# Issuing the stack pieces of Q's and K's high parts behind ScalarE's copies

### Which function is being tuned?

```python
h = jnp.maximum(_layernorm(x, axis=-1), 0.0)
q, k, v = split_heads(h @ Wq.T), split_heads(h @ Wk.T), split_heads(h @ Wv.T)
a = jnp.einsum('bhnd,bhmd->bhnm', q, k) * 512 ** -0.5 + 2 * adj
p = softmax(a);  x = x + merge_heads(jnp.einsum('bhnm,bhmd->bhnd', p, v)) @ Wo.T
h = jnp.maximum(_layernorm(x, axis=-1), 0.0)
x = x + relu(batchnorm(adj @ (h @ expert_w[top1])))
```

### Which lines change?

Token K waits for the four high parts first, issues the four pieces that hold Q_hi over K_hi, and then waits for the four low parts and issues the other eight. The wait for the stack's old contents moves ahead with the first four. ScalarE's pieces in the first pair stay behind the low parts.

```diff
-    def stack_pieces(g, rows):
-
-        for s, (a, b) in enumerate(((Q_HI, K_HI), (Q_LO, K_HI), (Q_HI, K_LO))):
+    def stack_pieces(g, rows, parts=(0, 1, 2)):
+
+        for s in parts:
+            a, b = ((Q_HI, K_HI), (Q_LO, K_HI), (Q_HI, K_LO))[s]
             for r in rows:
...
                 elif token == "K":
+                    rows = range(R // 2 if isinstance(j, int) and j == 0 and g == 0 else R)
+                    wait(sp, qk_hi_ready, 4 * (j + 1))
+                    wait(sp, scored, STEPS * (j - 1) + C * (g + 1))
+                    for dst, src in stack_pieces(g, rows, (0,)):
+                        sp.dma_start(dst, src).then_inc(stacked[g], 16)
                     wait(sp, qk_split, 4 * (j + 1))
-                    wait(sp, scored, STEPS * (j - 1) + C * (g + 1))
-                    first = isinstance(j, int) and j == 0 and g == 0
-                    for dst, src in stack_pieces(g, range(R // 2 if first else R)):
+                    for dst, src in stack_pieces(g, rows, (1, 2)):
                         sp.dma_start(dst, src).then_inc(stacked[g], 16)
```

### What did one profiled run look like?

One profiled execution on the slowest core, in us unless ns is written; L12 is line 12 of the kernel. 1 busy time (PEld: TensorE's weight loads), 2 busy tenths in 40 slices (PEclk: granted clock), 3 DMA queues, 4 the chain that ended last, 5 costly groups with the idle time before them and its releaser, 6 DMA issues.

```text
span 1426.3 us, 38122 instructions
## 1 busy us (share of the span) xinstructions
PE 1380.2 (97%) x11138; PEld 1227.8 (86%) x11139; DVE 1122.9 (79%) x2697; ACT 1003.5 (70%) x3153; POOL 445.5 (31%) x532
## 2 busy tenths in 40 slices
PE   7899999999999999999999999999979999999987
PEld 7788999999999999999989999999968888888865
DVE  5677888888888888888888888888788777776776
ACT  4667777777777777777777777777786656665487
POOL 0232333332333333233333323233334445444100
PEclk9899999999999999999999999999979999999999
DMA  5955665556666665555666665555644432222997
GB/s 183 251 148 148 155 164 148 136 136 149 156 157 156 156 161 150 138 136 147 156 157 156 156 160 152 140 136 145 178 110 147 159 118 85 90 76 84 322 405 293
DMA packets 141992, 228.26 MB, mean 160 GB/s; under 512 B 18548, under 2 KB 34932, under 8 KB 141940
## 3 DMA queue, kind: packets, MB, share of 16 engines
q1 hardware_dynamic: 133540, 211.12, 54.2%
q10 hardware_dynamic: 8400, 16.52, 3.1%
HBM read 88.10 MB, written 38.80 MB: 89 GB/s over the span
## 4 chain that ended last, share of the span: by engine, by line
PE 87%; DVE 3%; ACT 2%; issue 2%; SPq 2%; ACTq 1%; DMA 1%; DVEq 0%; POOL 0%; POOLq 0%
PE bank L51 48%; PE out_ps L51 12%; PE probT_ps L473 9%; PE scores_ps L470 5%; PE o_ps L492 4%; PE z_even_ps L1026 2%; PE z_odd_ps L1026 2%; PE bank L533 2%; SPq L286 2%; ACT sums L865 1%; DMA stack<-qk 1%; ACTq L632 1%; PE out_ps L1098 1%; PE router_ps L1036 1%; DVE logits L401 1%
## 5 line engine op out<-in xcount | busy, mean ns | idle before, releaser
L51 PE MATMUL bank<-w_hi 128*128 128x256 f32 (+1 forms) x2560 | 564.3, 313 | 2.2 <-DVE w_hi L450 2.2
L342 ACT ACTIVATE prob<-logits,neg_max 128x128 f32<-128x128 f32 x1024 | 400.5, 395 | 144.8 <-DVE neg_max L406 143.3
L302 POOL TENSOR_TENSOR prob<-prob,norm 128x512 f32<-128x512 f32 x256 | 266.8, 1042 | 720.0 <-DVE norm L417 720.0
L51 PEld LDWEIGHTS bank<-w_hi 128*128 128x128 f32 x2560 | 419.6, 193 | 34.7 <-issue 13.8
L51 PE MATMUL bank<-w_hi,w_lo 128*128 128x256 f32 x1024 | 291.4, 285 | 0.0
L401 DVE SCALAR_TENSOR_TENSOR logits<-scores_ps,adj 128x512 f32<-128x512 f32 x256 | 176.8, 690 | 91.1 <-PE scores_ps L470 84.3
L470 PE MATMUL scores_ps<-stack 96*128 96x128 f32 x1024 | 211.0, 293 | 18.3 <-DMA stack<-qk 8.4
L470 PEld LDWEIGHTS scores_ps<-stack 96*128 96x128 f32 x1024 | 200.8, 207 | 32.1 <-issue 17.5
L473 PE MATMUL probT_ps<-ident,prob 128*128 128x128 f32 x1016 | 223.6, 295 | 0.0
L51 PEld LDWEIGHTS bank<-w_hi,w_lo 128*128 128x128 f32 x1024 | 197.8, 193 | 0.0
L342 ACT ACTIVATION_READ_ACCUMULATOR prob<-logits,neg_max 128x1 f32 x1024 | 195.7, 191 | 0.0
(11 more groups left out here) (149 smaller groups left out, 2327.2 us busy)
## 6 DMA issues: line engine op xcount, KB each, us to landing
stack<-qk SPq DMA_DIRECT2D x762, 128.0 KB, 2.3
x_in<-in_x SPq DMA_DIRECT2D x32, 512.0 KB, 3.5
x_res<-in_x SPq DMA_DIRECT2D x64, 256.0 KB, 2.9
x_dram<-x_res SPq DMA_DIRECT2D x64, 256.0 KB, 2.8
x_in<-x_dram SPq DMA_DIRECT2D x32, 512.0 KB, 3.6
y<-outs ACTq DMA_DIRECT2D x15, 1024.0 KB, 10.9
out_dram<-outs SPq DMA_DIRECT2D x20, 256.0 KB, 2.1
outs<-out_dram SPq DMA_DIRECT2D x5, 1024.0 KB, 10.4
```

Of the source, the lines that this page charges most:

```text
L51: last = nc.tensor.matmul(out, a, b, start=(n == 0), stop=(n == len(terms) - 1))
L302: nc.gpsimd.tensor_tensor(prob[:, slot], prob[:, slot], norm[:, slot].unsqueeze(2).to_broadcast([N, R, N]), ALU.mult).then_inc(normed, 1)
L342: last = nc.scalar.activation(prob[:, slot, r], logits[:, slot, r], ACT.Exp, bias=neg_max[:, slot, r:r + 1], accum_out=row_sum[:, slot, r: ...
```

### How fast was the old version?

| what | before |
|---|---|
| time, median of 3 runs | 1417.8 us (1416.02 to 1418.52) |
| profiled execution: time, span | 1428.02 us, 1426.3 us |
| TensorE matmuls busy | 1380.2 us (97%) |
| VectorE / ScalarE / GpSimd busy | 1122.9 / 1003.5 / 445.5 us |
| stack pieces issued by SyncE | 762 of 128 KB, median 2.3 us to landing |
| TensorE idle ahead of score matmuls, all causes | 18.3 us, of it 8.4 until a stack piece landed |
| chain that ended last: TensorE, issue of stack pieces, their landing | 87%, 2%, 1% |

### What was expected?

The prediction took TensorE to bound the loop. About 2 us from early waits and 3.4 us from the steady loop made 5.4 us, discounted to 4.6, giving 1413.2 us with a range of 1409.8 to 1416.8.

### Did it help?

About level: a run takes 0.37% less time than it did.

The change makes the kernel faster: 1412.66 us (median of 5 runs, 1411.57 to 1414.24) against 1417.82 us (5 runs, 1416.02 to 1420.46), a ratio of 0.9963 with a 95% interval of 0.9952 to 0.9975. That is 5.2 us, by the interval 3.5 to 6.8.

A forecast was written before the change was run, and what follows sets the result against it.

The forecast's parts named there:

- main mechanism: SyncE's twelve stack pieces: four go right behind ScalarE's copy, so the whole train should end about 0.65 us earlier.
- Two terms for the start-up: Early TensorE waits for pieces: nothing counted for the first pair, 0.65 us for each of three others, about 2 us together.
- The loop has no margin, though no wait is recorded: Steady loop, I0's start: released late by the last piece's landing; likely, about 0.12 us in some 28 pairs, 3.4 us.
- Train earlier by 0.65 us, its issue unchanged: SyncE's queue: four early pieces keep it busy about 2.6 us, past the 0.69 us subtraction; train ends about 0.65 us earlier.
- The second graph's pieces only move in the queue: Train of K1' on SyncE's queue: its parts are long made, so only its place in the queue moves.
- The first pair gains nothing: First pair's 5.0 us wait hangs on ScalarE's half of the pieces, which does not move; nothing counted.
- The next three pairs gain 0.65 us each: The other three early TensorE waits, 3.4 us in total, should each shrink by 0.65, about 2 us together.
- The start-up's sum: Four early waits of 8.4 us: nothing from the first, about 2 us together from the other three.
- The way to a slower end: Extra SyncE waits and reads beside the subtraction land the last piece 0.1 us later per pair: 1421 us; slower 0.07.

### Why was the prediction right, and where a step was off?

The forecast was 1413.2 us with a range of 1409.8 to 1416.8, faster; measured were 1412.66 against 1417.82. The direction, the size and the main mechanism held. Two terms for the start-up did not.

**Main cause.** Each pair's first score step waited for the last of twelve stack transfers, and that train of transfers started only after VectorE's last subtraction. With the four pieces that need no low part sent right behind ScalarE's copy of the high part, the whole train runs 0.7 us earlier, and TensorE meets its operands ready. In the loop a pair takes 32.007 us instead of 32.126; with the new order in the loop alone (from the fourth of 32 pairs on) the kernel took 1413.4 us against 1417.16, so the loop carries the larger share of 5.2 us.

**The loop has no margin, though no wait is recorded.** The prediction read it from two matmuls standing 0.22 us apart where others stood 0.10 and called it likely, not sure, 0.12 us a pair. It is right: the spacing is now 0.09, a pair is 0.119 us shorter, and 28 pairs make 3.3 us against 3.4 forecast. That the landing is the cause is shown by delay: with the train 0.51 us later a pair took 0.508 us more and the kernel 1430.87 us against 1417.49. Of the 0.7 us by which the train is now earlier the loop can use only 0.12, since TensorE's own work fills the rest: I0, a pair's first score step, now starts 1.0 to 1.1 us behind the landing of its last piece, where it was 0.32 to 0.37. Two readings on the way were off without harm. The prediction saw no pause for a piece from the fourth pair on, but the fourth has one of 1.2 us, which its own sum counts; from the fifth on there is none. And it took the 2.2 us from the last issue's end to I0 for the time a piece needs to land; the landing took some 1.85 us of them, the rest stands behind it.

**Train earlier by 0.65 us, its issue unchanged.** Right, a little more: the first issue stands 0.09 us instead of 0.81 us after the start of VectorE's subtraction, and twelve pieces still take 7.7 us.

**The second graph's pieces only move in the queue.** Right for the time: with that train put back by one extra transfer of 0.64 us, a pair still took 32.007 us and the kernel 1412.6 us. Not foreseen was that it has a second deadline: held back by 3.3 us against the score step, it made ScalarE's next Q copy, which overwrites what it reads, wait up to 1.7 us, and the kernel took 1431.8 us against 1417.49.

**The first pair gains nothing.** This step failed. The prediction argued that half of its pieces are ScalarE's, which do not move. ScalarE issues them at the same pace, but the last landed sooner: 4.7 to 4.9 us after its issue in four traces with the new order in the first pair, against 5.3 to 5.8 us in three with the old, and TensorE's wait for it is 4.2 to 4.4 us instead of 4.7 to 5.0, about 0.5 us less. What differs ahead of it is that SyncE now starts on its own pieces 1.5 us before ScalarE (27.39 against 28.87), where with the old order it started 0.2 to 0.6 us before (29.37 against 29.53 in the kernel before). What the prediction left out is that both trains share the DMA engines. The Trainium skill, page "DMA: Bandwidth & Descriptors", section "Issuing engines are not separate DMA queues", says that transfers started by ScalarE and SyncE run on the same 16 DMA engines and interleave. The trace of the kernel before agrees: with both at work in the first pair, SyncE's pieces took 5.4 us to land and ScalarE's 4.7 (medians), where the median over the whole run is 2.3. That this sharing is why the last landing moved is inferred, not isolated by a run; SyncE goes on with the second graph's pieces in both orders, so the engines are not simply left freer.

**The next three pairs gain 0.65 us each.** Mis-sized. The second pair's gain is not clear of the scatter between traces; into the third and fourth pairs it is 0.7 to 1.6 us each (32.0 to 32.3 us from one first score step to the next, against 33.0 to 33.6). More than the earlier start comes in there: with the old order the first graph's trains of these two pairs took 8.6 to 9.3 us instead of the loop's 7.7, with the new order 7.7 to 9.0. The longer ones hold single issues of up to 2.0 us instead of 0.60, each beside a packet on the DMA queue that the profile calls instruction. In two of the traces with the new order the fourth pair's packet stands ahead of the train (with the whole change at 120.65, the train starting at 122.12); what put it there, and how much of the gain that is, was not tried.

**The start-up's sum.** The prediction counted 2.0 us; with the new order in the first three pairs alone the kernel took 1414.98 us against 1417.16, 2.2 us, with an interval that reaches zero. That the two agree is in part luck: the run holds the first pair's gain, which the prediction put at nothing, and not the fourth's, which it counted.

**The way to a slower end.** The reads beside the subtraction cost nothing that the trace shows: it takes 0.69 us as before. The extra waits cost SyncE nothing that shows either, since the train still takes 7.7 us in the loop.

### What carries over to other kernels?

A list of waits that is empty does not mean that there is margin: look at the first weight load and the spacing of the first matmuls behind a semaphore, and compare them with a step that waits for nothing. When a train of transfers is limited by its issue, let the pieces that are ready go first; here four pieces, 2.5 us of issue, covered a subtraction of 0.69 us, and the train ended 0.7 us earlier. Before a transfer is moved later, find every reader and every writer that waits for it: here the copy that overwrites its source came due well before the matmul that uses its result.

### What did the runs show that was not expected?

- A semaphore met just in time cost TensorE about 0.12 us in each of 28 pairs and was put down to "issue", not to the transfer (6.4 us of weight-load idle time in 25 pairs). Only with a further delay of 0.51 us did the profile name the DMA (8.5 us in 25 pairs).
- With SyncE starting on its pieces 1.5 us before ScalarE in the first pair instead of 0.2 to 0.6, the last of ScalarE's six landed about 0.7 us sooner after its issue (4.7 to 4.9 us in four traces, 5.3 to 5.8 in three). Why is not settled.
- Single issues of a stack piece took up to 1.99 us where the usual one takes 0.60. In all seven traces each one above 1.1 us overlaps a packet on DMA queue 8 of the kind instruction (in the kernel before, 1.75 us beside a packet of 1.38, and 1.99 beside one of 1.58). They stand before 130 us and after 1000 us, in the start-up, the loop's first pass and behind the loop; from 160 to 1000 us there is not one.
